# Window attention block: the low half of the score bias moved into spare contraction rows of the transposed score matmul, and three operations reordered

### Which function is being tuned?

```python
h = ln(x, norm1_g, norm1_b)                      # then rolled by 3 and cut into windows, (1024, 49, 48)
qkv = (xw @ qkv_w + qkv_b).reshape(-1, N, 3, NH, HD).transpose(2, 0, 3, 1, 4)
attn = jnp.einsum('bhnd,bhmd->bhnm', q * SCALE, k)
attn = attn + rpb[None]                          # position bias, one 49 x 49 table per head
attn = attn.reshape(B, NW, NH, N, N) + MASK[None, :, None]
attn = softmax(attn)
out = jnp.einsum('bhnm,bhmd->bnhd', attn, v).reshape(-1, N, C)
x1 = shortcut + (out @ proj_w + proj_b)          # windows put back
return x1 + gelu(ln(x1) @ fc1_w + fc1_b) @ fc2_w + fc2_b
```

### What was edited?

The low table `bt_l` is no longer added by a matmul of its own. Its values are placed by DMA in the rows of the query operands that were unused, and the matching rows of the key operands hold an identity. The two levels of the contraction need different identities, so the low level gets a second copy of the key blocks, `KB`, which is filled anew in every unit by a DMA from `KAg`, and constants are placed in both buffers at the start (and the tables of the last strip of windows when that begins). The table in the MLP's weight buffer moves elsewhere to make room. Two pieces are also reordered: on TensorE `scores(t, par, 1)` goes in front of the transposes, and on VectorE `ln_sum` goes in front of `rmax(2)`.

```diff
+KROWS = TROW + G
+PLACES = ((slice(LOW, ROWS), 1, slice(0, LOW)), (slice(KROWS, FULL), 1, slice(GP, GP + FULL - KROWS)),
+          (slice(KROWS, KROWS + 16), 0, slice(GP + FULL - KROWS, GP + FULL - KROWS + 16)),
+          ...
+            def second_block(u, par):
+                sp.wait_ge(s_kg[1], done(u))
+                sp.dma_start(KB[par][0:LOW, :, :, :].rearrange("p w g n -> p (w g n)"),
+                             KAg[par][0:LOW, :, :, :].rearrange("p w g n -> p (w g n)")).then_inc(s_kb[par], 16)
 ...
@@ SyncE step
                     for hp in range(HP):
                         sp.dma_start(Qh[par][hp:ROWS:HP, :, hp, :, :], QAB[par][hp:ROWS:HP, :, :, :]).then_inc(s_tb[par], 16)
+                    if not (isinstance(t, int) and t == 0):
+                        second_block(t, par)
                     wait(sp, s_pv, PAIRS * done(t - 2))
 ...
+                if isinstance(t, int) and 0 <= t < 2:
+                    if t == 0:
+                        second_block(t, par)
+                    else:
+                        place_identity(par, 1)
+                    place_constants(par)
+                    place_in_blocks(par, low_rows[0].rearrange("p a w n -> p (a w n)"))
 ...
@@ ScalarE step
-                    nc.scalar.activation(KAg[par][:, :, 0, 0:N], KA[par][:, :, :], ACT.Copy,
-                                         scale=grow[:, 0:1]).then_inc(s_kg[0], 1)
+                    nc.scalar.activation(KAg[par][0:KROWS, :, 0, 0:N], KA[par][0:KROWS, :, :], ACT.Copy,
+                                         scale=grow[0:KROWS, 0:1]).then_inc(s_kg[0], 1)
 ...
@@ t_scores
+                        pe.wait_ge(s_kb[upar], 8 * (u - upar) + 16)
 ...
                     bias_pair(bank, bt_h, wrapped(u, late), p, True)
-                    bias_pair(bank, bt_l, wrapped(u, late), p, False)
                     for w in range(2):
                         for level in range(2):
                             i = nc.tensor.matmul(bank[:, w * COLS:(w + 1) * COLS],
-                                                 KAg[upar][:, 2 * p + w, :, :].rearrange("p g n -> p (g n)"),
+                                                 (KAg, KB)[level][upar][:, 2 * p + w, :, :].rearrange("p g n -> p (g n)"),
                                                  Qh[upar][:, level, :, 2 * p + w, :], start=False, stop=True, skip_group_check=True)
 ...
@@ TensorE step: before the transposes instead of after them
+                if exists(t):
+                    wait(pe, s_mT, done(t - 1))
+                    scores(t, par, 1)
                 if exists(t - 3):
 ...
@@ VectorE step
                     k_low(0)
-                if exists(t):
-                    rmax(2)
                 if exists(t + 3):
                     dve.wait_ge(s_x[new], 8 * (t + 3 - new) + 16)
                     ln_sum(dve, t + 3, t + 4)
+                if exists(t):
+                    rmax(2)
 ...
+                    for part in range(HP):
+                        expand_low(0, part)
+                    expand_low(0, HP).then_inc(s_expanded, 1)
```

More of the change, by code:

```diff
@@ L63 @@
 FRONT = 2
+KROWS = TROW + G
+BLR = HP * UW * N
+KB_AT = 2 * (WCOLS + WF1)
+PLACES = ((slice(LOW, ROWS), 1, slice(0, LOW)), (slice(KROWS, FULL), 1, slice(GP, GP + FULL - KROWS)),
+          (slice(KROWS, KROWS + 16), 0, slice(GP + FULL - KROWS, GP + FULL - KROWS + 16)),
+          (slice(KROWS + 16, KROWS + 19), 0, slice(GP + FULL - KROWS + 16, AP_)),
+          (slice(KROWS + 19, KROWS + 20), 0, slice(LOW, LOW + 1)))
 def exists(u):
@@ L101, in sem @@
             return ctx.enter_context(nc.semaphore(name))
-        xres = sb("xres", [PT, UNITS, CH * C], f32)
+        xres_all = sb("xres", [AP_, UNITS, CH * C], f32)
+        xres = xres_all[0:PT, :, :]
         nmean = sb("nmean", [PT, UNITS, CH], f32)
@@ L119, in swin_block_kernel @@
         xtok = sb("xtok", [PT, CH, FULL], f16)
-        hT_all = sb("hT_all", [FULL, DEEP, CH * PT], f16)
-        htok_all = sb("htok_all", [PT + 1, DEEP - 1, CH * FULL], f16)
+        hT_flat = sb("hT_all", [FULL, KB_AT + UW * FULL], f16)
+        hT_all = hT_flat[:, 0:DEEP * CH * PT].rearrange("p (d n) -> p d n", d=DEEP)
+        htok_all = sb("htok_all", [FULL, DEEP - 1, CH * FULL], f16)
         hT = [hT_all[:, i, :].rearrange("p (c n) -> p c n", n=PT) for i in range(DEEP)]
@@ L176, in swin_block_kernel @@
         s_kg = [sem(f"k_blocks_of_group{g}_ready") for g in range(G)]
+        s_kz = sem("k_groups_cleared")
+        s_kb = [sem(f"second_k_blocks_ready{i}") for i in range(2)]
+        s_expanded = sem("bias_low_expanded")
+        s_saved = sem("last_strip_bias_saved")
+        s_rowq = sem("bias_low_rows_in_q_placed")
+        s_rows = [sem(f"bias_low_rows_in_blocks_placed{i}") for i in range(2)]
+        s_ident = [sem(f"identity_rows_placed{i}") for i in range(2)]
         s_vz = sem("k_blocks_cleared")
@@ L333, in swin_block_kernel @@
         w32, wqkv = room[0:HL, 0:WCOLS], room[0:HL, WCOLS:WCOLS + WF1]
[L334 to L337, removed]
+        tables32 = htok_all[:, :, :].rearrange("p d n -> p (d n)").bitcast(f32)
+        mask32 = tables32[0:AP_, 0:4 * COLS].rearrange("p (k n) -> p k n", n=COLS)
+        rpb32 = tables32[0:AP_, 4 * COLS:6 * COLS].rearrange("p (k n) -> p k n", n=COLS)
+        w2f = tables32[:, 6 * COLS:6 * COLS + 3 * C].rearrange("p (k n) -> p k n", n=C)
         gain = sba("gain", [2 * C, 2], f32)
@@ L347, in swin_block_kernel @@
         xT = [sba(f"xT{i}", [HL, UW, GP], f16) for i in range(2)]
+        KB = [hT_flat[:, at:at + UW * FULL].rearrange("p (w g n) -> p w g n", g=G, n=GP) for at in (KB_AT, 0)]
+        low_rows = [xres_all[:, UNITS - 8 + 4 * i:UNITS - 4 + 4 * i, :].rearrange("p u c -> p (u c)").bitcast(f16)[:, 0:BLR]
+                    .rearrange("p (a w n) -> p a w n", a=HP, n=N) for i in range(2)]
+        strip_rows = nc.dram_tensor("strip_rows", (AP_, BLR), f16, kind="Internal").ap()
         QAB = [sba(f"QAB{i}", [FULL, 2, UW, N], f16) for i in range(2)]
@@ L424, in clear_blocks, with place_in_q, place_in_blocks, place_identity @@
                     sp.dma_start(flat, zeros[:, 0:8 * PAIRS * HP * CP]).then_inc(s_zero, 16)
+            def place_in_q(par, rows):
+                for hp in range(HP):
+                    sp.dma_start(QAB[par][LOW + hp:ROWS:HP, 1, :, :].rearrange("p w n -> p (w n)"),
+                                 rows[hp:LOW:HP, hp * UW * N:(hp + 1) * UW * N]).then_inc(s_rowq, 16)
+            def place_in_blocks(par, rows):
+                for hp, others in ((0, slice(1, 3)), (1, slice(0, 3, 2)), (2, slice(0, 2))):
+                    src = rows[hp:LOW:HP, :].rearrange("p (a m) -> p a m", a=HP)[:, others, :]
+                    sp.dma_start(Qh[par][LOW + hp:ROWS:HP, 1, others, :, :].rearrange("p a w n -> p a (w n)"), src)\
+                      .then_inc(s_rows[par], 16)
+                for dst, level, src in PLACES[1:]:
+                    sp.dma_start(Qh[par][dst, level, :, :, :].rearrange("p a w n -> p (a w n)"), rows[src, :]).then_inc(s_rows[par], 16)
+            def place_identity(par, level):
+                for dst, at, src in PLACES:
+                    if at == level:
+                        n = dst.stop - dst.start
+                        sp.dma_start((KAg, KB)[level][par][dst, :, :, :].rearrange("p w g n -> p w (g n)"),
+                                     idt[src, :].unsqueeze(1).to_broadcast([n, UW, FULL])).then_inc(s_ident[par], 16)
+            def place_constants(par):
+                sp.dma_start(KB[par][TROW:KROWS, :, :, :].rearrange("p w g n -> p (w g n)"),
+                             KAg[par][TROW:KROWS, :, :, :].rearrange("p w g n -> p (w g n)")).then_inc(s_ident[par], 16)
+            def place_identities():
+                sp.wait_ge(s_kz, 1)
+                sp.wait_ge(s_const, NCONST)
+                for par in range(2):
+                    place_identity(par, 0)
+                place_identity(0, 1)
+            def second_block(u, par):
+                sp.wait_ge(s_kg[1], done(u))
+                sp.dma_start(KB[par][0:LOW, :, :, :].rearrange("p w g n -> p (w g n)"),
+                             KAg[par][0:LOW, :, :, :].rearrange("p w g n -> p (w g n)")).then_inc(s_kb[par], 16)
             def step(t, par, late):
@@ L429, in step @@
                     sp.wait_ge(s_zero, NZERO)
+                    sp.wait_ge(s_expanded, 1)
+                    early = low_rows[0].rearrange("p a w n -> p (a w n)")
+                    for k in range(2):
+                        place_in_q(k, early)
                 if exists(t - 1):
@@ L443, in step @@
                     wait(sp, s_st, PAIRS * done(t - 2))
+                    if isinstance(t, int) and t == 0:
+                        sp.wait_ge(s_rowq, 16 * 2 * HP)
+                    if isinstance(t, int) and EDGE <= t < EDGE + 2:
+                        sp.wait_ge(s_rowq, 16 * HP * (3 + t - EDGE))
                     for hp in range(HP):
```

(61 more changed lines are left out.)

### What did one profiled run look like?

One profiled execution on the slowest core, in us unless ns is written; L12 is line 12 of the kernel. 1 busy time (PEld: TensorE's weight loads), 2 busy tenths in 40 slices (PEclk: granted clock), 3 DMA queues, 4 the chain that ended last, 5 costly groups with the idle time before them and its releaser, 6 DMA issues. The chain is left out here.

```text
span 993.8 us, 45261 instructions
## 1 busy us (share of the span) xinstructions
PE 939.2 (95%) x16004; PEld 753.7 (76%) x16004; DVE 892.8 (90%) x2003; ACT 764.9 (77%) x1736; POOL 781.9 (79%) x981
## 2 busy tenths in 40 slices
PE   2699999999999999999999999999999599999998
PEld 1378888888888888888888888888887356666665
DVE  7779999999999999999999999999987679999997
ACT  3488888888888888888888888888886545555554
POOL 6278888888888888888888888888886867777771
PEclk9999999999999999999999999999999669999999
DMA  5122322222222222222222222223222135555555
GB/s 194 47 72 78 79 76 67 67 73 79 74 76 67 67 73 79 74 76 67 67 73 79 74 76 67 67 74 82 73 64 52 26 81 113 119 118 117 113 117 107
DMA packets 140117, 80.61 MB, mean 81 GB/s; under 512 B 106035, under 2 KB 139092, under 8 KB 140070
## 3 DMA queue, kind: packets, MB, share of 16 engines
q1 hardware_dynamic: 139750, 79.91, 32.6%
q10 hardware_dynamic: 320, 0.07, 0.0%
HBM read 10.48 MB, written 9.63 MB: 20 GB/s over the span
## 5 line engine op out<-in xcount | busy, mean ns | idle before, releaser
L474 POOL TENSOR_TENSOR pl<-p 113x294 f16<-113x294 f32 x512 | 348.4, 692 | 51.5 <-ACT p L569 40.7
L916 DVE TENSOR_REDUCE rowmax<-banks 113x12 f32<-113x588 f32 x256 | 192.6, 752 | 45.3 <-PE banks L727 45.1
L744 PE MATMUL banks<-Qh,KAg 128*128 128x147 f16 x2048 | 217.6, 227 | 0.0
L569 ACT ACTIVATE p<-banks 113x294 f32<-113x294 f32 x512 | 207.7, 420 | 9.0 <-PE banks L744 6.2
L744 PEld LDWEIGHTS banks<-Qh,KAg 128*128 128x128 f16 x2048 | 166.2, 96 | 31.0
L760 PE MATMUL banks<-Vb,p 113*128 113x36 f16 x3072 | 183.5, 180 | 0.9 <-POOL pl L474 0.9
L760 PE MATMUL banks<-Vb,pl 113*128 113x36 f16 x1536 | 169.1, 180 | 0.0
L760 PEld LDWEIGHTS banks<-Vb,p 113*128 113x128 bf16 x3072 | 161.6, 97 | 1.1 <-POOL pl L474 1.1
L713 PE MATMUL banks<-bs_h,idt 113*128 113x294 f16 x512 | 146.6, 293 | 13.9 <-DVE mT L942 3.4
L1154 ACT ACTIVATE gel<-banks 128x448 f32<-128x448 f32 (+1 forms) x192 | 91.0, 511 | 84.9 <-PE banks L1185 84.0
L713 PE MATMUL banks<-bt_h,idt 113*128 113x294 f16 x512 | 148.2, 289 | 2.1 <-DMA Qh<-mT 1.4
(11 more groups left out here) (148 smaller groups left out, 2703.0 us busy)
## 6 DMA issues: line engine op xcount, KB each, us to landing
Qh<-QAB SPq DMA_DIRECT2D x192, 98.0 KB, 2.2
Vb<-Vn SPq DMA_DIRECT2D x256, 54.0 KB, 2.0
xres<-in_x SPq DMA_DIRECT2D x64, 147.0 KB, 2.2
KAh<-KA SPq DMA_DIRECT2D x192, 49.0 KB, 1.9
out_y<-ybuf SPq DMA_DIRECT2D x64, 147.0 KB, 2.4
Qh<-KAh SPq DMA_DIRECT2D x4, 588.0 KB, 4.9
Qh<-mT SPq DMA_DIRECT2D x128, 4.6 KB, 2.2
Vb<-KAh SPq DMA_DIRECT2D x2, 432.0 KB, 5.4
```

Source lines behind the costliest of these rows:

```text
L474: nc.gpsimd.tensor_tensor(pl[p % 4][:, :, :, 0:N].rearrange("p a w n -> p (a w) n"), p32[p % 4][:, :, :, 0:N].rearrange("p a w n -> p (a w ...
L569: nc.scalar.activation(p32[p % 4][:, :, :, 0:N].rearrange("p a w n -> p w a n"), src, ACT.Exp, scale=1.0 / SB).then_inc(s_exp, 1)
L744: i = nc.tensor.matmul(bank[:, w * COLS:(w + 1) * COLS], KAg[upar][:, 2 * p + w, :, :].rearrange("p g n -> p (g n)"), Qh[upar][:, level, : ...
L916: nc.vector.tensor_reduce(rowmax[:, 2 * p:2 * p + 4, :].rearrange("p (k w) a -> p k (w a)", k=2), sc[0:AP_, :, 0:2 * COLS].rearrange("p k ...
```

### What were the times without the change?

| | before |
|---|---|
| median time | 995.58 us |
| profiled execution's own time | 995.58 us |
| its span in the profile | 993.8 us |
| TensorE matmul busy | 939.2 us, 95% |
| VectorE busy | 892.8 us, 90% |
| GpSimd busy | 781.9 us, 79% |
| ScalarE busy | 764.9 us, 77% |
| DMA queue 1, share of 16 engines | 32.6% |
| granted TensorE clock | full, but for two of 40 slices at the change from attention to MLP |

### What happened to the run time?

The kernel now needs 1.9% more time.

The changed kernel took 1014.46 us, the median of four runs (1012.78 to 1016.25), against 996.84 us for the kernel before (four runs, 993.55 to 998.66): a ratio of 1.0187, 95% interval 1.0167 to 1.0206. The forecast was 963 us. The profiled execution has a span of 1014.2 us, against 993.8 before.

A forecast was written before the change was run, and what follows sets the result against it. The prediction took TensorE to set the pace in the attention stage, with VectorE becoming second pacemaker after the change. It summed 995.6 - 38 + 5 = 963 us, with a range of 944 to 983 us.

The forecast's parts named there:

- 38 us gained: Attention stage: a unit shrinks from about 11.5 to 10.9 us, 0.6 us saved, 38 us in all.
- 5 us added: At the start, four expansions on VectorE and some thirty small transfers, plus the copy per unit off the path: 5 us.
- What the matmuls cost: Attention stage, TensorE: eight removed matmuls at 0.13 us each, 1.0 us a unit, 66 us over 64 units as ceiling.
- What a unit would gain: Attention stage: some new gaps between evenly loaded engines, a unit of 10.9 us, 0.6 us saved.
- VectorE becomes the pacemaker: Attention stage: VectorE needs 10.6 us a unit, TensorE then about 10.4, so VectorE becomes the second pacemaker.
- its gaps would close: Attention stage: VectorE idles mostly for scores from TensorE; those gaps, with the two reorderings, can close.
- What the set-up would cost: At the start, expansions and small transfers landing after about 2 us each, TensorE partly idle; 5 us with the unit copy.
- The strongest rival of the forecast: Every unit: new copy holds TensorE 2.2 us, 77 us more, about 1073 us; slower by over 0.5% had chance 0.06.
- The half clock: At the change of stages: the half clock stays as it is, no change in time.

### Why was the prediction wrong?

**Main cause.** The one-time transfers that put the low table in its rows stand in SyncE's in-order queue in front of transfers that TensorE needs, once at the start and again when the last strip of windows begins. With the ten transfers a unit at the strip left out (two units), and TensorE's waits for them, the kernel took 998.8 us instead of 1014.5, so they cost 15.7 us, nearly the whole distance to the kernel before. SyncE issues one transfer about every 0.6 us. In unit 56, the first of the strip, ten of them and a load held the transfer of the row maxima, which the transposed scores need, from 691.25 to 697.28 us. With the transfers of the row maxima of four units issued by ScalarE instead, all placements in place, the wait of 5.1 us at the strip fell to 1.1 and the kernel took 1009.0 us. With a wait for placed rows that stood at the end of a step (6.0 us in the changed kernel) also moved to the place where its rows are read, it took 1004.0 us, and the next unit's row maxima, still issued behind that unit's placements, held TensorE for 3.9 us. Not all of it is the held row maxima: with these out of the queue, TensorE still waited for the landing of placed rows, 1.1 and 2.1 us at the strip and 3.6 us at the start, where they were issued no earlier than before.

The forecast had two terms, 38 us gained and 5 us added. By the runs below 14.1 us were gained and 32.3 added, so both terms were wrong, and the second turned the sign.

**What the matmuls cost, right.** The forecast read 0.13 us for each of the low table's matmuls from the distance between starts, not 0.29 from their duration, so 1.0 us of TensorE a unit and 66 us as the ceiling. In the traces this holds: by the distance between starts the eight matmuls took 0.99 us of a unit before (mean of ten units from 410 us on), and they are gone after, while the other matmuls of the pair start as far apart as they did. The 0.8 us of it that the units did not give back went into new waits of TensorE. Two of them in the changed kernel, between 400 and 520 us, are for VectorE (engine and line that waited, releaser: us, times, longest):

```profile
PEld banks L800 <- DVE mT L1045: 3.9, 11, 0.4
...
PEld banks L338 <- DVE xtok L332: 3.0, 11, 0.3
```

**What a unit would gain, wrong by three.** The forecast was a unit of 10.9 us, 0.6 less, 38 us in all. Units went from 11.47 to 11.27 us, which is 13 us over 64 units. The kernel before without these matmuls took 991.2 us (11.40 us a unit), and with both reorderings too 982.2 us (11.27). The idea that VectorE becomes the pacemaker fits: it is busy 113.1 of 120 us, or 10.6 us a unit, as forecast. The step that failed is that its gaps would close since they were waits for TensorE. By the waits in both directions these were half of a round trip through two score banks, in which TensorE waits for the maxima in turn: with the matmuls away VectorE waited 7.4 us in 120 for scores, against 7.1 with them. With the two reorderings these closed (0.6 us are left), and others opened, 3.3 us before the low half of the keys above all (`KA`; the last figures are the idle time before and its releaser):

```profile
L1019 DVE TENSOR_REDUCE rowmax<-banks 113x12 f32<-113x588 f32 x42 | 31.4, 748 | 0.6
...
L992 DVE SCALAR_TENSOR_TENSOR KA<-banks,KM 128x392 f16<-128x392 f32 x20 | 11.3, 566 | 3.3 <-ACT KM L631 2.1
```

Which part of the 0.65 us that VectorE still idles in a unit could be had by another order wasn't tried, nor was either reordering alone.

**What the set-up would cost, wrong, and this turned the sign.** The forecast had 5 us, for the start alone, where TensorE is idle in part anyway. It left out that the change does it again at the last strip, where the kernel is full, and it priced a transfer by its landing of about 2 us and not by its turn in the queue. The placements at the strip cost 15.7 us. Leaving those of the start out too gave 5.5 us more, although VectorE then had to clear their rows (1.7 us). Set beside the kernel before with the matmuls gone and the pieces reordered (982.2 us), what was still left of the change, identities, table expansion, the store of the strip's rows and the copy in every unit, took it to 993.2 us with this clearing. Counted from one VectorE copy of the transposed row maxima to the next, which comes once a unit, 7.5 of these 11 us lie before unit 6 (2.7 of them before the first such copy: 1.0 that the changed kernel has too, and the clearing) and 3.4 us in units 55 to 62. No run takes these parts one by one. The ladder of medians, in us:

```
kernel before                                   996.3
low table's matmuls left out                    991.2    -5.0
both reorderings                                982.2    -9.1
the rest of the set-up, and the clearing        993.2   +11.1
low table placed at the start, no clearing      998.8    +5.5
low table placed again at the last strip       1014.5   +15.7
```

**The strongest rival of the forecast didn't happen.** It was that the new copy holds TensorE for its landing in every unit, 77 us. The copy takes 3.3 us to land, but steady units take 11.27 us with it and without it.

**The half clock, right where it was forecast, but it came elsewhere too.** At the change of stages it stayed: about 31 us of it, by a clock of 0.50 in 780 to 805 us and 0.60 in 805 to 812 before, and 0.69 in 786 to 835 after. The forecast didn't have it in two further places, at the start and at the strip, where it followed TensorE's new waits. After the idle 5.1 us the granted clock is 0.51 (the lower level, 1.2 GHz) for some 5 us:

```profile
700.00:705.00 5.00, 4.46 (x46) 3.64 (x47) 1.47 (x3) 2.44 (x5) 2.15 (x3) 0.51 0.44 116
705.00:708.50 3.50, 3.50 (x92) 3.30 (x89) 3.39 (x10) 3.27 (x8) 2.61 (x4) 1.00 0.27 59
708.50:714.60 6.10, 0.12 (x5) 0.01 (x1) 0.22 (x1) 0.15 (x1) 1.07 (x2) 0.76 0.42 110
714.60:719.00 4.40, 4.34 (x37) 3.42 (x38) 2.49 (x6) 2.19 (x5) 2.99 (x4) 0.56 0.07 19
```

TensorE issues 46 matmuls in 5 us after the first idle stretch and 92 in the 3.5 us that follow. So a wait can cost more than its length: in the changed kernel the three waits of over 2 us in units 55 and 56 sum to 13.5 us (2.38, 5.10, 6.03), while units 55 to 59 took 15.8 us more than without the placements. That the rest is the half clock is likely, but no run sets it apart.

**What stays open.** Why the stretch from the last unit's copy of its row maxima to the end is 3.0 us longer than before (232.0 against 229.1 us); the run with nothing placed at the strip had 2.3 of it (231.4 us), the one with nothing placed at all 0.9 (230.0 us). Where the 3.4 us in units 55 to 62 come from with nothing placed there is open too.

### What carries over to other kernels?

Price a one-time transfer by where it stands in its queue: count the transfers of the step, take the distance between issues (0.6 us here), and see which transfer behind them an engine waits for. Look for every place where "once" happens, since work at a change of phase in the full pipeline costs more than the same at the start (20 placements each here: 15.7 us at the strip, 5.5 + 1.7 = 7.2 us at the start). A gap in front of a busy engine need not close when the engine it waits for gets less work: if the wait is half of a round trip through shared buffers, the waits in the other direction show it. And a wait belongs in front of the first instruction that reads the data, not at the end of a step.

### What did the runs show of the hardware?

What delayed the held transfers was their turn in SyncE's queue and not the load on the DMA engines: in the steady part SyncE's issue of one transfer between on-chip buffers took 0.56 to 0.63 us in the median, whether it carried 4.6 KB (0.58 us) or 192 KB (0.56 us), while the mean busy share of the DMA engines was 0.38 (0.34 in 675 to 740 us, where the strip begins). The Trainium skill says in "DMA: Bandwidth & Descriptors", section "Issuing engines are not separate DMA queues", that starting transfers on several engines saves only the time that a sequencer takes to start them, which it calls usually small relative to the transfer itself. The runs fit the first half: four pairs of transfers moved from SyncE to ScalarE gave 5.5 us with the same bytes. The second half is about one transfer, and here 0.6 us of issuing stand against 2.2 to 3.3 us to landing; summed up it is not small, since fourteen transfers a unit, 14 x 0.6 = 8.4 of 11.3 us, leave the queue no room for ten more.
